# Transformer block on 8 cores: output weights and x wait for the second xT, and two w2 pieces join the loads of the last E1 phase

## Chip, cores and metric

The kernel runs as one program on the 8 cores of one Trainium2 chip. Each core works on its own 4 sequences; nothing is exchanged. The time is device time of the slowest core, in microseconds.

## The reference

x has 32 sequences of 2048 tokens of 1024 elements. The layer is

```
x = layernorm(x + attention(x))          # q, k, v projections, 8 query heads, one k/v head of 128
x = layernorm(x + moe_ffn(x))
```

- attention: q = x Wq + bq and k, v = x Wkv + bkv; a sinusoidal position term is added to q and k; scores are causal and scaled by 1/sqrt(128); the softmax is over keys; the heads' outputs are multiplied by Wo.
- moe_ffn: tokens stand in groups of 32. Wc gives 128 logits per token (32 experts x 4 sets); in each group every (expert, set) takes the token with the largest logit. W1 (1024 to 32), relu and W2 (32 to 1024) run on that token, and the result is added back to its row.

## The kernel before

**Blocks.** A core has 16 blocks of 512 tokens (4 per sequence), in four batches of 4 blocks. For each block n: K, V and Q from xT(n), which is x transposed (1024 x 512, bf16); scores, exponential and PV, head by head, in steps of two key tiles; transposes of the heads' outputs; WO (the product with wo, plus x, plus the layer norm); the gate (logits and the permutation). After the blocks of a batch an E1 phase runs (`e1_phase`): the chosen tokens are gathered for 8 chunks of 128 elements and multiplied by W1, all chunks summed in PSUM. E2 (the product with W2, in 16 pieces `w2`, each 0.5 MB) and the scatter (`unit_scatter`) follow, spread between the attention steps of the next blocks, or alone after the last batch. E2's results are stored to memory (`rp_scratch`) and read back as `rpe`, since the scatter needs them in another order.

**How the order comes about.** The kernel writes out five instruction streams before anything runs. A planner (`Prog`, line 29) keeps a clock per engine and one for all transfers (280 KB per us, plus 2 us), with costs written in the code. `segment` takes whatever the planner's clocks say can start first. Each stream is then fixed and runs in order, waiting on semaphores. `cast_any` chooses the engine of a cast by these clocks; `when_reached` puts off an issue until the planner's TensorE clock has reached the landing of what it needs. SP's stream issues most loads, POOL's those that cast f32 to bf16 on the way (xT, the weight pieces `cw`).

**The start.** Lines 332 to 353. SP loads the two halves of xT(0) in f32 (`st_x`), the pe of block 0, the four pieces of wq (`st_q`), the pe of block 1. ACT's queue loads wkv. Casts to bf16 follow: two halves of xT(0), wkv, four pieces of wq. `xT_tok[0]` is the list of the two casts; for every other block `xT_tok[n]` is a list of one load. POOL loads xT(1) (2 MB read, 1 MB written) when the second wq piece has landed. Then `load_wo` (line 355) issues on SP the four pieces of wo, each in the place where a wq piece was staged and waiting for that piece's cast, then four x tiles of block 0 (`load_x`, `xw`), wc and b2; on POOL xT(2), when the fourth wo piece has landed. The casts of wo follow by `when_reached`. xT(3) is loaded by POOL after the Q of block 0, since it takes the place of xT(0) (`xTb`).

**K.** `unit_k` (line 439) makes 8 matmuls of 128x512, one per 128 elements of x; the first waits for xT, wkv and a free bank. It is line 442 of the profile.

**The last E1 phase.** For the last batch E2 has room for all 16 w2 pieces at once (`w2e`): 0 to 6 lie where wq and others lay and are loaded after the last Q. In the phase, `extra` is a list of loads: the first is taken in the second of the eight chunks, one per chunk, so seven in all; what is left of it is issued after the last chunk. Then come pieces 13 to 15 and ten tiles `x2f`. Each chunk's w1 (1 MB) is loaded two chunks ahead, when the experts of the chunk whose place it takes are done. Pieces 13 to 15 lie where qT, kT, vS and pr were (`w2e`, QT + 8 KB on, 4 KB each). pr0 and pr1 also serve the gathers of this phase.

Of the kernel before, what the change touches and what calls it, by code (L numbers as in the profile page):

```python
# [14 lines left out]
T, NSEQ, D, H, CH = 2048, 4, 1024, 8, 8  # L15
# [114 lines left out]
def build_nc():  # L130
    nc = bass.Bass("TRN2", target_bir_lowering=False)
    P = Prog(nc)

    def ext(name, shape, dt=F32):
        return nc.dram_tensor(name, shape, dt, kind="ExternalInput").ap()
# [8 lines left out]
    dwo = ext("wo", [128, CH * 1024])  # L144
# [20 lines left out]
    o = [17 * KB]  # L165

    def at(name, shape, dtype, off):
        return nc.alloc_sbuf_tensor_at(name, shape, dtype, offset=off).ap()
# [76 lines left out]
    st_o = at("st_o", [128, 8192], F32, U)  # L245
# [19 lines left out]
    free = [None] * 8  # L265
# [3 lines left out]
    const_tok = {}  # L269
# [10 lines left out]
    xT_tok, pe_tok, xw_tok = {}, {}, {}  # L280
# [5 lines left out]
    def when_reached(toks, issue):  # L286
        pending.append((toks, issue))
# [17 lines left out]
    def pe_of(n):  # L305
        return pe_1 if n == 1 else pe_s

    def xbuf(n):
        return xTa[n] if n < 3 else xTb

    def load_xT(n, after=()):
        s, qb = divmod(n, NQB)
        src = dxT[s].rearrange("(c p) t -> p c t", p=128)[:, :, qb * 512: qb * 512 + 512]
        xT_tok[n] = [P.dma("gpsimd", xbuf(n).rearrange("p (c t) -> p c t", c=CH), src,
                           f"d_xT{n}" if n < 3 else "d_xT", [qkv_done[0 if n == 3 else n - 1]] if n > 2 else after,
                           size=2097152)]
        if n > 3:
            P.when[xT_tok[n][0]] += 10.0

    def cast_any(dst, src, after, cols):  # L320

        t0 = P.at(after)
        done = [(max(P.clock[e], t0) + 0.15 + cols * c, e)
                for e, c in (("scalar", 0.0008), ("vector", 0.00105), ("gpsimd", 0.00117))]
        cost, e = min(done)
        cost -= max(P.clock[e], t0)
        if e == "scalar":
            return P.act(lambda e: e.copy(dst, src), after, cost=cost)
        return (P.dve if e == "vector" else P.pool)(lambda e: e.tensor_copy(dst, src), after, cost=cost)


    staged = {}
# [22 lines left out]
    def load_wo():  # L355
        for i in range(4):
            sl = slice(i * 2048, i * 2048 + 2048)
            staged[f"o{i}"] = P.dma("sync", st_o[:, sl], dwo[:, sl], f"c_o{i}", [const_tok[f"wq{i}"]], size=1048576)
            when_reached([staged[f"o{i}"]], lambda i=i, sl=sl: wo_tok.append(
                cast_any(w_o[:, sl], st_o[:, sl], [staged[f"o{i}"]], 2048)))  # L360

        for t4 in range(4):
            load_x(0, t4)
        staged["c"] = P.dma("sync", st_c, dwc, "c_c")
        staged["b"] = P.dma("sync", st_b, db2, "c_b")
        load_xT(2, [staged["o3"]])

        def small():
            const_tok["wc"] = cast_any(w_c, st_c, [staged["c"]], 1024)
            const_tok["b2"] = cast_any(b2, st_b, [staged["b"]], 1024)  # L370
        when_reached(list(staged.values()), small)
# [4 lines left out]
    cast1, cast2 = [None] * 16, [None] * 16  # L376
# [16 lines left out]
    def mbank():  # L393
        b = min(ring["ids"], key=lambda i: P.at([free[i]]))
        ring["ids"].remove(b)
        ring["ids"].append(b)
        ap = (S[b // 2][:, (b % 2) * 512: (b % 2) * 512 + 512] if b < 4 else X[:, (b - 4) * 512: (b - 4) * 512 + 512])
        return b, ap
# [40 lines left out]
    def unit_k(n):  # L439
        b, ps = mbank()  # L440
        for c in range(CH):
            t = P.pe(lambda e, c=c: e.matmul(  # L442
                ps, w_kv[:, c * 256: c * 256 + 128], xbuf(n)[:, c * 512: c * 512 + 512],
                start=(c == 0), stop=(c == CH - 1)),
                xT_tok[n] + [const_tok["wkv"], free[b]] if c == 0 else (), done=(c == CH - 1), cols=512)
        free[b] = P.dve(lambda e: e.scalar_tensor_tensor(
            kT[n % 5], ps, bk, pe_of(n), ALU.add, ALU.add), [const_tok["bk"], pe_tok[n], t])
        kv_tok[n] = [free[b], None]
# [116 lines left out]
    x2b_free = {}  # L565

    def load_x(n, t4):
        s, qb = divmod(n, NQB)
        r0 = qb * 512 + t4 * 128
        xw_tok[(n, t4)] = P.dma("sync", xw[t4], dx[s, r0: r0 + 128, :], f"d_xw{t4}", [xw_free[t4]])  # L570
# [143 lines left out]
    def e1_phase(s, extra=()):  # L714

        extra = list(extra)
# [51 lines left out]
        for i in range(rounds + lag):  # L768
            if i < rounds:
                c, k, part = i // (2 * K), i % (2 * K) // 2, i % 2  # L770
# [42 lines left out]
            for i in range(2):  # L813
                load_w2(s, i)
        if s == LAST:
            for i in range(13, 16):
                w2e_free[i] = [cast2[15], x2b_free[s]]
                load_w2(s, i)
            for tl in [0, 1, 2, 3, 4, 5, 6, 7, 10, 11]:
                load_x2f(s, tl)  # L820

# [2 lines left out]
    def w2_buf(s, rr):  # L824
        return w2s[rr % 2] if s < LAST else w2e[rr]

    def load_w2(s, rr):
        after = [cast2[15], w2_free[rr % 2], w1_done[s]] if s < LAST else w2e_free[rr]
        w2_tok[(s, rr)] = P.dma("sync", w2_buf(s, rr), cw2[rr], f"d_w2{rr % 2}" if s < LAST else f"d_w2e{rr}", after)

    w2e_free = {}
# [64 lines left out]
    def load_x2f(s, tt):  # L896
        i = tt if s == LAST else tt % 4
        n = BATCHES[s][tt // 4]
        sq, t16 = n // NQB, n % NQB * 4 + tt % 4
        if tt < 4 or s < LAST:  # L900
            after = [x2f_free[i], w2_free[0], w2_free[1], w1_done[s]]
        elif tt in (8, 9):
            after = [at_free[NB - 1]]
        else:
            after = [x2b_free[s]]
        x2f_tok[(s, tt)] = P.dma("sync", x2l[i], dx2[sq, t16 * 128: t16 * 128 + 128, :],
                                 f"d_x2f{i}", [spill_tok[(sq, t16)]] + after)
# [205 lines left out]

    casts = [(0.4 + 3.2 * i / 32, i) for i in range(32)]
    unit_k(0)
    unit_v(0)
    for h in range(8):
        unit_q(0, h)
    load_wo()
    ring["ids"] = [6, 7]  # L1120
    for s, blocks in enumerate([range(0, 5), range(5, 9), range(9, 13), range(13, 16)]):
        segment(blocks)
        if s == LAST:
            break
        drain(["FFN"])
        drain(["GATE"])
        if s == 0:
            assert not casts
            flush(True)
            cast_over += wo_tok + [const_tok["wkv"], const_tok["wc"], const_tok["b2"]]  # L1130
            load_w1(0)
            load_w1(1)
        flush(True)
        e1_phase(s)
    flush()
    ring["ids"] = list(range(8))
    for i in [7, 8]:
        w2e_free[i] = [cast2[15], pv_tok["t"]]
    add_block(NB)
    drain(["T", "WO", "GATE", "FFN"])  # L1140
    flush(True)
    for i in range(9, 13):
        w2e_free[i] = [cast2[15], at_free[NB - 1]]
    extra = [(load_w2, i) for i in range(7, 13)] + [(load_x2f, tt) for tt in (8, 9)]
    e1_phase(LAST, extra)
    add_block(NB + 1)
    drain(["FFN"])
# [92 lines left out]
```

How the kernel before makes its waits and increments, by code:

```python
    def run(self, name, e):  # L101
        for build, need, sig, n in self.streams[name]:
            if build is None:
                for s, v in need:
                    e.wait_ge(self.sem[s], v)
                continue
            for s, v in need[:-1]:
                e.wait_ge(self.sem[s], v)
            i = build(e)
            if need:
                s, v = need[-1]
                i.wait_op(self.sem[s], v, "sem-ge")
            if sig is not None:
                i.then_inc(self.sem[sig], n)
```

## Time and profile before

| | us |
|---|---|
| median of 3 timed runs (1845.06 to 1848.81) | 1847.6 |
| the profiled execution | 1832.81 |
| its span on the slowest core (core 3) | 1831.2 |
| spans of all cores | 1809.7 to 1831.2 |
| PE busy, 85% of the span | 1562.0 |
| DVE, 62% | 1142.5 |
| ACT, 54% | 988.0 |
| POOL, 29% | 522.9 |

The profile is of one execution, on its slowest core. PE is TensorE's matmuls, PEld its weight loads, DVE VectorE, ACT ScalarE, POOL GpSimd, SP the queue that issues transfers. Busy time is an average over stages; which stage waits for what stands in the chain of waits and the timeline.

### The profile page before, as it was taken

Reading aid. Unit: us, or ns where it says so; the run is one execution under the profiler, and the core shown is the slowest. Engines: PE = TensorE matmul, PEld = TensorE weight load, DVE = VectorE, ACT = ScalarE, POOL = GpSimd, SP = SyncE. Lnnn points to the kernel's source line nnn. Section 1 sums busy time; section 2 is a strip of 40 time slices with the busy share of each in tenths; the row PEclk is TensorE's granted clock in tenths of the full one; section 3 lists DMA queues with packets and bytes.
Section 4 is the critical chain, followed back from the end, with each engine's and each line's share of the span. In section 5 each row is a group of like instructions: output and inputs, shape, how many; then the busy total and the mean of one; then the engine's idle time right before and its main releaser. Section 6 shows DMA issues by size and latency. Waiting matters only on the chain.

```text
span 1831.2 us, 36386 instructions; the slowest of 8 cores (1809.7 to 1831.2 us)
## 1 busy us (share of the span) xinstructions
PE 1562.0 (85%) x15296; PEld 830.7 (45%) x15296; DVE 1142.5 (62%) x2300; ACT 988.0 (54%) x1417; POOL 522.9 (29%) x907
## 2 busy tenths in 40 slices
PE   4699999989988989889997998989997999777633
PEld 2355666534644545434553644533553556323200
DVE  1456544687654665887654574788555566777745
ACT  3445657467765636356774834447674757146500
POOL 1143140302103062721303053540301224730046
PEclk9899999999999999999999999999999999988855
DMA  8999882435557498943737598964556669868997
GB/s 255 194 156 138 147 157 46 119 122 152 197 154 243 163 279 291 286 167 121 221 139 213 180 261 288 273 218 156 148 179 185 221 205 354 281 242 292 342 284 301
DMA packets 120965, 383.18 MB, mean 209 GB/s; under 512 B 10000, under 2 KB 29488, under 8 KB 107616
## 3 DMA queue, kind: packets, MB, share of 16 engines
q1 hardware_dynamic: 84096, 282.10, 47.4%
q0 software_dynamic: 36560, 97.70, 22.7%
q8 instruction: 120, 1.97, 0.4%
q10 hardware_dynamic: 144, 1.05, 0.2%
q14 instruction: 45, 0.37, 0.1%
HBM read 281.19 MB, written 148.90 MB: 235 GB/s over the span
## 4 chain that ended last, share of the span: by engine, by line
PE 63%; DMA 18%; DVE 11%; ACT 4%; POOL 2%; issue 2%; SPq 1%; POOLq 0%; DVEq 0%; ACTq 0%
PE X L520 12%; PE X L417 10%; PE S L492 10%; PE X L595 9%; PE X L735 7%; DMA xTb<-xT 5%; DMA rp_scratch<-rpn 4%; PE X L853 3%; DMA rpe<-rp_scratch 3%; PE S L759 3%; DVE pTn L539 3%; DMA xT<-xT 2%; PE X L442 2%; ACT pr L499 2%; PE X L454 2%
## 5 line engine op out<-in xcount | busy, mean ns | idle before, releaser
L499 ACT ACTIVATE pr<-S 128x1024 bf16<-128x1024 f32 (+2 forms) x640 | 564.1, 903 | 330.7 <-PE S L492 324.3
L520 PE MATMUL X<-vS,pr 128*128 128x129 bf16 x4352 | 363.3, 220 | 24.8 <-DVE pTn L539 23.0
L520 PEld LDWEIGHTS X<-vS,pr 128*128 128x128 bf16 x4352 | 285.8, 98 | 146.3 <-DVE pTn L539 53.2
L492 PE MATMUL S<-qT,kT 128*128 128x512 bf16 (+3 forms) x1280 | 341.7, 348 | 7.9 <-DVE e1tmp L785 5.4
L404 ACT CAST rpn<-X 128x512 bf16<-128x512 f32 x280 | 162.4, 591 | 152.0 <-PE X L853 117.9
L595 PE MATMUL X<-w_o,atT 128*128 128x512 bf16 x992 | 235.2, 385 | 9.6 <-ACT rpn L404 6.9
L417 PE MATMUL X<-xTb,w_q 128*128 128x512 bf16 x864 | 204.5, 383 | 5.9 <-ACT atT L404 1.6
L404 ACT CAST gq<-X 128x512 bf16<-128x512 f32 x270 | 153.5, 589 | 91.1 <-PE X L735 71.3
L405 DVE CAST gq<-X 128x512 bf16<-128x512 f32 x242 | 164.3, 690 | 29.7 <-PE S L759 10.7
L424 DVE SCALAR_TENSOR_TENSOR qT<-X,bq_s,pe_s 128x512 bf16<-128x512 f32 x116 | 86.9, 749 | 119.2 <-PE X L417 119.1
L853 PE MATMUL X<-w2s,inr 128*128 128x512 bf16 x384 | 135.7, 381 | 28.2 <-DVE xw L602 10.6
L507 DVE TENSOR_TENSOR pr<-pr,tri_s 128x256 bf16<-128x256 bf16 x256 | 86.5, 338 | 107.6 <-ACT pr L499 104.9
L595 PEld LDWEIGHTS X<-w_o,atT 128*128 128x128 bf16 x992 | 95.1, 99 | 121.2 <-ACT rpn L404 10.9
L602 DVE TENSOR_TENSOR xw<-xw,X 128x512 f32<-128x512 f32 x124 | 84.6, 682 | 98.3 <-PE X L595 97.7
L405 DVE CAST rpn<-X 128x512 bf16<-128x512 f32 x168 | 113.7, 687 | 51.1 <-PE X L853 27.6
L579 POOL TENSOR_SCALAR rsd<-bag 128x1 f32<-128x1 f32 x128 | 29.1, 227 | 391.8 <-DVE bag L578 366.5
L95 POOL DMA_DIRECT2D xTb<-xT x13 | 12.0, 922 | 413.5 <-PE X L853 218.8
L417 PEld LDWEIGHTS X<-xTb,w_q 128*128 128x128 bf16 x864 | 81.5, 98 | 98.5 <-issue 3.4
L492 PEld LDWEIGHTS S<-qT,kT 128*128 128x128 bf16 x1280 | 102.9, 98 | 46.1 <-DVE e1tmp L785 8.0
L539 DVE TENSOR_TENSOR pTn<-X,rc 128x256 bf16<-128x256 f32 x256 | 108.7, 425 | 8.8
L574 DVE BATCH_NORM_STATS2 bst<-xw 128x6 f32<-128x512 f32 x136 | 94.5, 695 | 7.0
L735 PE MATMUL X<-pmd,x2b 128*128 128x512 bf16 x256 | 81.8, 405 | 10.5 <-DVE x2T L636 5.9
(137 smaller groups left out, 1948.2 us busy)
## 6 DMA issues: line engine op xcount, KB each, us to landing
rp_scratch<-rpn SPq DMA_DIRECT2D x128, 512.0 KB, 5.6
rpe<-rp_scratch SPq DMA_DIRECT2D x56, 1024.0 KB, 11.8
xw<-x SPq DMA_DIRECT2D x64, 512.0 KB, 6.2
w1s<-cw SPq DMA_DIRECT2D x32, 1024.0 KB, 5.6
x_scratch<-xw POOLq DMA_DIRECT2D x60, 512.0 KB, 6.9
x2f<-x_scratch SPq DMA_DIRECT2D x52, 512.0 KB, 8.0
y<-x2f POOLq DMA_DIRECT2D x52, 512.0 KB, 8.9
w2s<-cw SPq DMA_DIRECT2D x48, 512.0 KB, 4.7
```

The source lines that it names most:

```text
L404: return P.act(lambda e: e.copy(dst, src), after, cost=act_cost)
L405: return P.dve(lambda e: e.tensor_copy(dst, src), after, cost=dve_cost)
L417: t = P.pe(lambda e, c=c: e.matmul(ps, w_q[:, c * 1024 + h * 128: c * 1024 + h * 128 + 128], xbuf(n)[:, c * 512: c * 512 + 512], start=(c ...
L424: free[b] = P.dve(lambda e: e.scalar_tensor_tensor(slot, ps, bq[:, h: h + 1], pe_of(n), ALU.add, ALU.add), [const_tok["bq"], pe_tok[n], ol ...
L492: t = P.pe(lambda e, kc=kc, q0=q0, col=col, w=w, slot=slot: e.matmul(S[sl][:, col: col + w], kT[slot][:, (kc % 4) * 128: (kc % 4) * 128 + ...
L499: ex = P.act(lambda e: e.activation(out=pr[pl][:, 0: width], in_=S[sl][:, 0: width], func=AF.Exp, bias=-CSHIFT, scale=SCALE), [pr_free[pl] ...
L520: t = P.pe(lambda e, kc=kc, q0=q0, col=col, sub=sub, c0=c0, slot=slot: e.matmul(PV[sub // 2][:, c0: c0 + 129], pr[pl][:, col + sub * 128 - ...
L539: rc_free[hb] = P.dve(lambda e, hb=hb: e.tensor_tensor(view(pTn[slot], hb * 256, (128, 2), (1, 128)), view(PV[hb], 0, (132, 2), (1, 128)), ...
L574: t = P.dve(lambda e: e.bn_stats(bst[stat][:, half * 6: half * 6 + 6], buf[:, half * 512: half * 512 + 512]), [tok] if half else [tok, sta ...
L595: t = P.pe(lambda e, h=h: e.matmul(ps, atT[:, h * 512 + t4 * 128: h * 512 + t4 * 128 + 128], w_o[:, h * 1024 + half * 512: h * 1024 + half ...
L735: done[j] = P.pe(lambda e, j=j, tt=tt: e.matmul(X[:, j * 512: j * 512 + 512], x2b[:, tt * 1024 + c * 128: tt * 1024 + c * 128 + 128], oper ...
L853: t = P.pe(lambda e: e.matmul(ps, inr[:, (q * 2 + hf) * 128: (q * 2 + hf) * 128 + 128], w2[:, ql * 1024 + dh * 512: ql * 1024 + dh * 512 + ...
```

## The change

Three edits.

1. The four wo pieces wait for xT(1) too. SP's stream runs in order, so the x tiles of block 0, wc, b2 and what follows are issued behind them.
2. K waits for the first entry of `xT_tok[n]` at its first matmul and for the last entry at its fifth.
3. In the last E1 phase w2 pieces 13 and 14 wait for the last PV and not for the last gather, and stand in `extra` behind piece 12, ahead of the two `x2f` tiles. Piece 15 is issued as before.

```diff
     def load_wo():
         for i in range(4):
             sl = slice(i * 2048, i * 2048 + 2048)
-            staged[f"o{i}"] = P.dma("sync", st_o[:, sl], dwo[:, sl], f"c_o{i}", [const_tok[f"wq{i}"]], size=1048576)
+            staged[f"o{i}"] = P.dma("sync", st_o[:, sl], dwo[:, sl], f"c_o{i}", [const_tok[f"wq{i}"]] + xT_tok[1],
+                                    size=1048576)
...
             t = P.pe(lambda e, c=c: e.matmul(
                 ps, w_kv[:, c * 256: c * 256 + 128], xbuf(n)[:, c * 512: c * 512 + 512],
                 start=(c == 0), stop=(c == CH - 1)),
-                xT_tok[n] + [const_tok["wkv"], free[b]] if c == 0 else (), done=(c == CH - 1), cols=512)
+                [xT_tok[n][0], const_tok["wkv"], free[b]] if c == 0 else [xT_tok[n][-1]] if c == 4 else (),
+                done=(c == CH - 1), cols=512)
...
         if s == LAST:
-            for i in range(13, 16):
-                w2e_free[i] = [cast2[15], x2b_free[s]]
-                load_w2(s, i)
+            w2e_free[15] = [cast2[15], x2b_free[s]]
+            load_w2(s, 15)
...
-    for i in [7, 8]:
+    for i in [7, 8, 13, 14]:
         w2e_free[i] = [cast2[15], pv_tok["t"]]
...
-    extra = [(load_w2, i) for i in range(7, 13)] + [(load_x2f, tt) for tt in (8, 9)]
+    extra = [(load_w2, i) for i in (7, 8, 9, 10, 11, 12, 13, 14)] + [(load_x2f, tt) for tt in (8, 9)]
     e1_phase(LAST, extra)
```

## Rows read from the trace of the kernel before

**Rows 1.** First line of the page; spans and granted clock, core 7.

```profile
span 1831.2 us, 36386 instructions; the slowest of 8 cores (1809.7 to 1831.2 us)
...
core 7: 1828.5 us, clock 0.949
```

**Rows 2.** The page's chain of waits, shares of the span.

```profile
PE 63%; DMA 18%; DVE 11%; ACT 4%; POOL 2%; issue 2%; SPq 1%; POOLq 0%; DVEq 0%; ACTq 0%
```

**Rows 3.** The chain in order of time, 0 to 130 us: start, us, what.

```profile
28.63 31.29 DMA xT<-xT
```

**Rows 4.** Timeline, 0 to 75 us, core 3: start, us, instruction, idle before.

```profile
18.90 1.89 ACT L328 CAST w_kv<-st_kv 128x2048 bf16<-128x2048 f32 x1
...
20.85 3.60 PE L442 MATMUL S<-xTb,w_kv 128*128 128x512 bf16 x8 [20.85 <-ACT w_kv L328]
...
28.51 10.75 SPq L95 DMA_DIRECT2D st_o<-wo  x4
...
37.01 1.90 ACT L328 CAST w_q<-st_q 128x2048 bf16<-128x2048 f32 x1 [1.98 <-DMA st_q<-wq]
...
48.50 0.39 PE L554 MATMUL X<-ident_s,pTn 128*128 128x128 bf16 x4
...
59.97 3.60 PE L442 MATMUL X<-xT,w_kv 128*128 128x512 bf16 x8 [11.08 <-DMA xT<-xT]
...
65.81 1.89 ACT L328 CAST w_o<-st_o 128x2048 bf16<-128x2048 f32 x1
...
72.47 1.91 ACT L328 CAST w_o<-st_o 128x2048 bf16<-128x2048 f32 x1
```

**Rows 5.** Queue shares (packets, MB, engines): 31-33.1, 33.1-37, 55-60, 65-70 us.

```profile
q0 software_dynamic: 63, 0.06, 23.7%
...
q0 software_dynamic: 178, 0.18, 31.8%
...
q1 hardware_dynamic: 455, 1.61, 97.5%
...
q0 software_dynamic: 640, 0.65, 96.6%
```

**Rows 6.** Waits of PE on core 7, 40 to 80 us: total, times, longest.

```profile
PE X L442 <- DMA xT<-xT: 9.1, 1, 9.1
```

**Rows 7.** Stretches of core 3: length, busy by engine, PEclk, DMA share, GB/s.

```profile
60.00:64.00 4.00, 4.00 (x13) 1.73 (x14) 0.40 (x1) 0.08 (x1) 0.00 (x0) 0.50 1.07 221
64.00:70.00 6.00, 5.49 (x59) 3.61 (x58) 3.93 (x13) 4.58 (x5) 0.00 (x0) 0.86 1.10 158
```

**Rows 8.** Chain at 95.91 and 114.22, POOL's timeline, landing of xTb's load.

```profile
95.91 1.73 PE X L595 x8
...
114.22 1.90 PE X L442 x8
...
101.55 0.24 POOL L579 TENSOR_SCALAR rsd<-bag 128x1 f32<-128x1 f32 x1 [2.70 <-DVE bag L578]
...
xTb<-xT POOLq DMA_DIRECT2D x1, 1024.0 KB, 27.7
```

**Rows 9.** Last phase: SP's timeline, chain, SP's queue shares in 1669-1672, 1672-1675.

```profile
1666.89 0.91 SPq L95 DMA_DIRECT2D x2l<-x_scratch  x2
...
1672.45 1.98 SPq L95 DMA_DIRECT2D w2e<-cw  x3
...
1666.53 6.79 DMA w1s<-cw
...
1687.55 15.86 DMA rp_scratch<-rpn
...
q1 hardware_dynamic: 151, 1.04, 98.8%
...
q1 hardware_dynamic: 247, 0.90, 95.4%
```

**Rows 10.** Waits of all engines for transfers, 700 to 1550 us.

```profile
PE X L442 <- DMA xTb<-xT: 8.5, 2, 7.4
```

## The prediction, made before the changed kernel ran

> **What bounds the kernel now.** I read the spans of the cores first, then the page's chain of waits, then, since the edits touch two places only, the chain, the timeline and the queue shares of the first 75 us and of the last E1 phase.
>
> The cores' spans [rows 1] run from 1809.7 to 1831.2 us. Core 3 ends last, core 7 2.7 us earlier; the execution took 1832.8 us, 1.6 us more than the longest span. The three timed runs have a median of 1847.6 us, 14.8 us above the profiled one. I make the sum on the profiled execution and subtract it from the median. By engine the chain [rows 2] is 63% PE, 18% DMA and 11% DVE, so a stall of PE that is removed early should shorten the whole, unless a transfer is next.
>
> In the first 60 us the chain's longest piece [rows 3] is a transfer: the second xT (block 1, 2 MB read, cast to 1 MB by POOL's software queue), issued at 28.63 and landing 31.29 us later. Eight K matmuls follow at 59.97. In the timeline [rows 4] PE finished the last transposes before them at 48.50 + 0.39 = 48.9 us and then stood for 11.08 us. The four wo pieces (4 MB) are issued from 28.51 to 39.3 in front of the x tiles, and they hold the DMA engines while xT1 crawls. In the queue shares [rows 5] the software queue had 31.8% of the engines from 33.1 to 37; nearly alone, in 65 to 70, it has 96.6%. So this stage is bound by DMA bandwidth and by who gets it.
>
> **Edit 1: wo (and, behind it on SP, the x tiles, wc, b2 and the pe of block 2) waits for xT1.** When does xT1 land now? Until 37 us the rivals of xT1 are the last wq pieces, already issued; q3's cast starts at 37.01 [rows 4]. Packets of xT1 are 1 KB written: 63 by 33.1 and 178 more by 37 [rows 5], so 241 of 1024. Left: 783 packets, 0.80 MB. Nearly alone, the software queue moved 640 packets in 5 us, 128 per us, so 6.1 us. A transfer lands with the slowest of the 16 engines, so I stretch 6.1 by a fifth, which is my choice, to 7.3: xT1 lands at about 44.5. Bounds: 43 without the lag; at worst the queue only doubles its old pace (178 packets in 3.9 us, 46 per us, twice that 91), and lands at 37 + 8.6 x 1.2 + 1 = 48.3. Both are before 48.9, where PE arrives. The stall goes whole: 11.08 us. On core 7, which could end last next, it was 9.1 us [rows 6].
>
> The clock comes on top. In 60 to 64 it was granted at 0.50 (1.2 GHz) and in 64 to 70 at 0.86 [rows 7]. The eight K matmuls took 3.60 us; the same eight for block 2 took 1.90 at full clock [rows 8]: 1.70 us back. The rest at half clock (0.14 / 0.5 x 6 = 1.7 us, at most half of that lost) I take at 0.4. Bounds 0 (if PE's short pauses before 49 let the clock fall anyway) and 2.5; I take 2.1. Sum: 11.1 + 2.1 = **13.2 us** on core 3. By the same rows core 7 would end at 1828.5 - 9.1 - 2.1 = 1817.3, core 3 at 1818.0: core 3 stays last and the 13.2 stands.
>
> What is late next? SP is blocked until xT1 lands; behind o0 are o1 to o3, four xw, wc, b2, pe. With xT1 at 44.5 and SP's queue moving 1.61 MB in 5 us when it has 97.5% of the engines [rows 5], a piece of 1.05 MB takes 3.3 us, and the first has some 2 us of start: the pieces land at 49.8, 53.1, 56.4 and 59.7. Their casts stand in ACT's stream, and ACT runs in order, with the exponentials of PE's steps behind them. Shifted by 13.2 us, the second and the last of them [rows 4] come up at 52.6 and 59.3: late by 0.5 and 0.4 us, not added up, since one wait absorbs the next. But the order is written by the planner, whose own landing times of the four pieces move by 2.0 us (it moves 1 MB in 3.75 us: xT1's end at 36.6 instead of o's start there), so the casts are placed about 2 us later in the work, at 54.6 and 61.3. Then none waits. Bounds 0 and 0.5; I take 0. The first cast stood ahead of the stall; if it stays there, ACT stands beside the K matmuls on PE until 49.8 and costs nothing.
>
> The xw tiles are wanted by WO's first group, 95.91 - 13.2 = 82.7 [rows 8]; 2 MB behind 59.7 are there by 70 even at two thirds of the rate. wc and b2 are cast by POOL; they land last of SP's, at 70 to 75, and may hold POOL till then, but behind them stand only casts of weight pieces through DMA until the first statistics, 101.55 - 13.2 = 88.4 [rows 8]. xT2's load on POOL waits for o3, so for 59.7. The xTb load issued right behind it took 27.7 [rows 8]; 59.7 + 27.7 = 87.4, wanted at 114.22 - 13.2 = 101. What is moved on SP and POOL thus has 12 us or more to spare, at a price of 0.
>
> The Trainium skill ("DMA: Bandwidth & Descriptors", section "Issuing engines are not separate DMA queues") speaks against the edit: transfers of all issuing engines run on the same 16 DMA engines and interleave, so the order changes and the work does not. The trace agrees with that half: in 65 to 70 the software queue gets nearly all of the engines once SP's has little left, and not before. By it the gain would be given back at the first consumer of a moved transfer, which is rival A.
>
> **Edit 2: K begun on half an xT.** For block 0 both halves are cast on ACT, and wkv's cast comes after them on ACT, at 18.90 [rows 4]; K starts at 20.85, released by it. The wait for wkv covers the second half on the same engine's semaphore. For all other blocks the list has one entry, so first and last are one. Price 0. If the order of the casts were another, the bound would be the 1.9 us of one cast; it isn't touched.
>
> **Edit 3: w2 pieces 13 and 14 among the loads of the last E1 phase.** The phase has eight chunks, and from the second on each takes one entry: seven. Pieces 7 to 12 fill six, as before; the seventh was x2f 8, issued right behind the last w1 with x2f 9 after it (1666.89) [rows 9], and is now piece 13; 14, x2f 8 and 9 follow at once. So 1 MB more enters the queue at about 1668 and not at 1672.45, where 13 to 15 waited for the last gather. This brings something only where the engines would be idle between. They were busy 98.8% of 1669 to 1672 and 95.4% of 1672 to 1675 by SP's queue alone [rows 9]: 3 x 0.012 + 3 x 0.046 = 0.2 us. Against it, the last w1, on the chain with 6.79 us to landing, has four loads behind it, not two, which it may have to share with. Bounds: 1 MB at the 0.90 MB in 3 us of 1672 to 1675 is 3.3 us, gained if all of it went, lost if all of it came ahead of the last w1's end. I take 0, by the busy shares.
>
> **The rivals.** A: *the wo pieces become the wait.* For it: ACT runs in order, and the engines that were full to 60 us are full still. If xT1 lands at 48 instead of 44.5 and SP's queue moves a piece in 4.2 us, o3 lands at 48 + 2 + 16.8 = 66.8, against its place at 61.3 in ACT: 5.5 us back, gain 7.7, time 1839.9. Against it: SP's queue moved 1.61 MB in 5 us when it had the engines. B: *edit 3 gives its bound as well:* the first store waits 15.86 us behind the queued loads [rows 9], for it; the full queue from 1669, against it. 1847.6 - 13.2 - 3.3 = 1831.1. C: *the gain doesn't reach the end:* 13 us are lost again at a later wait for a transfer, time 1847.6. Against it: the waits from 75 to 400 us name no transfer for any engine. D, the slower side: *the written order or the cores' overlap changes so that xTb loads come late.* Place: K of a later block, which waits until the load that followed the last Q is in. One such wait cost 7.4 us [rows 10]. It decides from three more of these on: 1847.6 - 13.2 + 22.2 = 1856.6; with two it is level. For it: the planner recomputes everything from the shifted landings; against it: the shift is 2 us in one block, and the planner's clocks can meet again by block 1.
>
> **How the numbers follow.** Likeliest, 0.68: 1847.6 - 13.2 = 1834.4, its own range 1831 to 1839 (clock 0 to 2.5, stall 9.1 to 11.1, spread of the three runs 1845.1 to 1848.8). A 0.12, of which 0.02 within the bound; B 0.07; C 0.06; D 0.07. About 0.2% (3.7 us) is what a measurement can tell from no change. Faster 0.68 + 0.10 + 0.07 = 0.85; same 0.02 + 0.06 = 0.08; slower 0.07. The range 1829 to 1844 leaves out C, D and the worst of A.
>
> **What would show it.** The xT1 load lands by 49; K of block 1 starts within 0.5 us of the transposes, near 49, and takes 1.9 us; the granted clock has no 0.50 slice there; xT2's load is issued near 60; ACT shows no wait for st_o above 1 us. In the last phase two w2 loads follow the last w1 and the first store still takes over 14 us. Wrong if K of block 1 still waits over 3 us, if a wait for st_o over 3 us appears on ACT, or if K of block 2 comes less than 10 us earlier than 114.2.

## The result, and the profile after

The changed kernel took 1836.6 us (median of 20 runs), the kernel before 1850.2 us on the same chips; the ratio is 0.9932, with a 95% interval of 0.9916 to 0.9949 (runs in which one die had a lower clock are left out of it). That is a gain of 0.68%, or 12.6 us, where 13.2 were forecast; the two medians, which take in all 20 runs, differ by 13.6. Two more comparisons of the same kernel, each on a single chip, gave 0.9927 [0.9896, 0.9957] and 0.9924 [0.9895, 0.9952].

The profiled executions alone would have hidden it. The page's first line and the spans of two cores, after:

```profile
span 1833.2 us, 36120 instructions; the slowest of 8 cores (1795.7 to 1833.2 us)
...
core 2: 1833.2 us, clock 0.948
core 3: 1806.2 us, clock 0.952
```

The slowest core has 1833.2 us against 1831.2 [rows 1], but the mean of the eight spans fell from 1822.1 to 1815.0 us. In the two further comparisons, over all the runs that the ratios rest on, this mean fell by 12.4 and 13.2 us. Why the slowest core says so little in one execution stands in the last section.

The timeline of core 2 (start, length, instruction, idle before), after; line 443 is K, 442 before:

```profile
21.85 3.60 PE L443 MATMUL S<-xTb,w_kv 128*128 128x512 bf16 x8 [21.85 <-ACT w_kv L328]
...
39.06 1.90 ACT L328 CAST w_q<-st_q 128x2048 bf16<-128x2048 f32 x1 [6.38 <-DMA st_q<-wq]
...
42.87 2.78 SPq L95 DMA_DIRECT2D st_o<-wo  x4
...
50.54 0.39 PE L556 MATMUL X<-ident_s,pTn 128*128 128x128 bf16 x4
50.77 0.33 PE L494 MATMUL S<-qT,kT 128*128 128x256 bf16 x2
50.93 1.89 PE L443 MATMUL X<-xT,w_kv 128*128 128x512 bf16 x8
...
51.52 1.89 ACT L328 CAST w_o<-st_o 128x2048 bf16<-128x2048 f32 x1
...
61.24 0.89 POOL L95 DMA_DIRECT2D xT<-xT  x1 [32.86 <-DMA st_o<-wo]
```

Against [rows 4]: K of block 1 follows the transposes at once, with no idle time printed, and takes 1.89 us and not 3.60. The wo pieces are issued at 42.87, when the second xT has landed; before at 28.51. Two score matmuls now stand ahead of K: the planner placed K two matmuls later, and the first wo cast behind K, for its own landing times had moved.

The queue shares of the same core in 33.1 to 37 us (packets, MB, share of the engines), after:

```profile
q0 software_dynamic: 576, 0.59, 105.5%
q1 hardware_dynamic: 51, 0.07, 9.7%
```

576 packets of xT1 in 3.9 us, where core 3 had 178 [rows 5]: 148 per us. And stretches of core 2 with the clock (third number from the end), after:

```profile
49.00:52.00 3.00, 2.06 (x19) 1.28 (x19) 2.03 (x8) 1.79 (x3) 0.00 (x0) 1.00 0.99 218
52.00:60.00 8.00, 6.87 (x76) 4.80 (x76) 5.05 (x14) 4.92 (x5) 0.00 (x0) 1.00 0.99 304
60.00:64.00 4.00, 3.00 (x22) 1.43 (x19) 1.80 (x8) 4.00 (x5) 2.76 (x4) 1.00 0.96 352
```

The clock stays at 1.00 where it was 0.50 [rows 7]. K of block 2 comes here:

```profile
103.42 1.90 PE L443 MATMUL X<-xT,w_kv 128*128 128x512 bf16 x8
```

Over the eight cores, K of block 1 started at a mean of 60.4 us before and at 49.2 after, K of block 2 at 115.1 and 101.8: 13.3 us, 11.2 of it ahead of K of block 1 and 2.1 between the two. Counted from K of block 0, which began 0.7 us later in the execution after, it is 14.0 us.

### The profile page after: what moved, and what is told of

Read it like the earlier page. It is cut to its first block, busy times and chain, and to the rows that moved or that the text cites. A ratio compares the mean times of both kernels' runs of the same rounds, so it can differ in the third digit from the quotient of the medians.

```text
span 1833.2 us, 36120 instructions; the slowest of 8 cores (1795.7 to 1833.2 us)
## 1 busy us (share of the span) xinstructions
PE 1535.1 (84%) x15030; PEld 831.1 (45%) x15296; DVE 1138.6 (62%) x2302; ACT 986.9 (54%) x1416; POOL 523.0 (29%) x906
## 4 chain that ended last, share of the span: by engine, by line
PE 59%; DMA 18%; DVE 10%; ACT 5%; issue 4%; POOL 2%; SPq 2%; POOLq 0%; another core or an unknown queue 0%; DVEq 0%; ACTq 0%
PE X L522 11%; PE X L418 10%; PE S L494 9%; PE X L597 7%; PE X L737 7%; DMA xTb<-xT 5%; DMA rp_scratch<-rpn 5%; DMA rpe<-rp_scratch 4%; PE X L854 3%; PE S L761 3%; ACT pr L501 3%; DVE pTn L541 2%; SPq L95 2%; PE X L456 1%; DMA y<-x2f 1%
## 5 line engine op out<-in xcount | busy, mean ns | idle before, releaser
L494 PE MATMUL S<-qT,kT 128*128 128x512 bf16 (+3 forms) x1188 | 321.3, 345 | 12.3 <-DVE e1tmp L787 4.7
L597 PE MATMUL X<-w_o,atT 128*128 128x512 bf16 x969 | 231.2, 383 | 9.5 <-ACT rpn L405 5.5
L854 PE MATMUL X<-w2s,inr 128*128 128x512 bf16 x358 | 128.2, 382 | 33.2 <-ACT rpn L405 11.0
L509 DVE TENSOR_TENSOR pr<-pr,tri_s 128x256 bf16<-128x256 bf16 x256 | 83.2, 326 | 107.8 <-ACT pr L501 105.4
L604 DVE TENSOR_TENSOR xw<-xw,X 128x512 f32<-128x512 f32 x124 | 84.5, 681 | 100.9 <-PE X L597 98.3
L761 PEld LDWEIGHTS S<-gq,w1s 128*32 128x32 bf16 x4096 | 45.4, 96 | 104.4 <-issue 99.0
```

The source lines that it names most:

```text
L494: t = P.pe(lambda e, kc=kc, q0=q0, col=col, w=w, slot=slot: e.matmul(S[sl][:, col: col + w], kT[slot][:, (kc % 4) * 128: (kc % 4) * 128 + ...
L597: t = P.pe(lambda e, h=h: e.matmul(ps, atT[:, h * 512 + t4 * 128: h * 512 + t4 * 128 + 128], w_o[:, h * 1024 + half * 512: h * 1024 + half ...
L761: t = P.pe(lambda e, qq=qq, b=b, es=es: e.matmul(S[r // 2][b * 32: b * 32 + 32, (r % 2) * 512 + qq * G: (r % 2) * 512 + qq * G + G], w1s[c ...
L854: t = P.pe(lambda e: e.matmul(ps, inr[:, (q * 2 + hf) * 128: (q * 2 + hf) * 128 + 128], w2[:, ql * 1024 + dh * 512: ql * 1024 + dh * 512 + ...
```

## The experiments

One table for all of them, read from the timelines of all eight cores of each profiled execution; all but the ratio are means over the eight cores, in us. K0, K1 and K2 are the starts of K of blocks 0, 1 and 2, "the end" is the end of the core's span, and "K1 wait" is PE's wait for xT1 ahead of K of block 1. The e kernels ran on one chip, the f kernels on a second and the g kernels on a third, each against the kernel before on the same chip; "the same, again" is the change on the second and on the third. Below the first row of the change, a ratio rests on 3 to 12 runs of the kernel and 7 to 20 of the kernel before.

| kernel | xT1, issue to landing | last wq cast after K0 | K1 after K0 | K1 wait | K2 after K1 | K2 to the end | ratio to before |
|---|---|---|---|---|---|---|---|
| before | 33.5 | 15.7 | 39.9 | 12.1 | 54.7 | 1707.0 | |
| change | 14.6 | 15.8 | 28.1 | 0 | 52.6 | 1713.3 | 0.9932 |
| the same, again | 14.5 | 14.8 | 27.0 | 0 | 52.6 | 1708.2 | 0.9927 |
| the same, again | 14.6 | 15.5 | 28.5 | 0 | 52.5 | 1711.5 | 0.9924 |
| e1 first edit alone | 15.3 | 16.2 | 28.7 | 0 | 52.5 | 1709.8 | 0.9907 |
| e2 the other two alone | 32.0 | 16.6 | 38.7 | 9.3 | 54.7 | 1710.3 | 0.9976 |
| e3 planner told, no wait | 31.8 | 16.4 | 39.2 | 10.3 | 54.2 | 1708.2 | 0.9974 |
| e4 wait, planner not told | 14.1 | 14.7 | 27.2 | 0 | 52.2 | 1709.5 | 0.9896 |
| f2 half of wo waits | 20.8 | 16.0 | 28.7 | 0.3 | 52.5 | 1704.2 | none |
| f3 loads of the last phase at once | 14.3 | 14.7 | 27.1 | 0 | 52.5 | 1709.2 | 0.9920 |
| f4 xT1 after the third wq piece | 10.8 | 12.2 | 25.7 | 0 | 53.1 | 1703.1 | 0.9914 |
| g1 f4 and e4 | 9.6 | 12.3 | 25.8 | 0 | 53.2 | 1711.0 | 0.9919 |
| g2 xT1 after the fourth | 9.5 | 12.5 | 26.3 | 0 | 53.5 | 1709.7 | 0.9927 |
| g3 K0 on a half | 14.2 | 18.5 | 31.2 | 0 | 52.7 | 1710.1 | 0.9908 |

**e1: the first edit alone.** Before, with

```diff
-[const_tok[f"wq{i}"]], size=1048576)
+[const_tok[f"wq{i}"]] + xT_tok[1], size=1048576)
```

> Only the first edit: the four wo pieces wait for the second xT. Theory 1 (the whole gain is the stall of PE ahead of the second block's K, removed): ratio to before 0.993, 0.991 to 0.995, as for the whole change; K of block 1 starts near 47 to 50 us in the span on every core, without a wait for a transfer, and takes 1.9 us. Theory 2 (a third or more of the gain comes from the two w2 pieces): ratio 0.996 or above.

Measured: 0.9907 [0.9874, 0.9940]. Waits for xT1: none on any core. The whole gain is there without the other two edits, as far as ratios from two chips can be compared.

**e2: the other two alone.** The change with that line as before.

> The first edit undone, the other two kept (K on half an xT, and w2 pieces 13 and 14 in the list of the last E1 phase). The five instruction streams are those of before but for the place of these two loads on SP. Theory 1: ratio 1.000, within 0.2%; K of block 0 starts when the cast of wkv ends, as before. Theory 2: 0.997 or below. A third: the four loads behind the last w1 delay it, the phase from the third w1 load to the last gather gets longer by 1 us or more (before 36.6 to 38.7 us by core), ratio 1.001.

Measured: 0.9976 [0.9953, 0.9998]. The timeline of core 0 has the stall as it was; core 5 alone had none:

```profile
19.45 1.89 ACT L328 CAST w_kv<-st_kv 128x2048 bf16<-128x2048 f32 x1
...
60.08 2.31 PE L442 MATMUL X<-xT,w_kv 128*128 128x512 bf16 x5 [11.77 <-DMA xT<-xT]
```

0.24% is at the edge of what the comparison can tell, and just over the 0.2% that I had allowed. e3, on the same chip against the same runs of before, has nothing of these two edits and gives much the same, 0.26%, so I do not put it down to them; where the 0.25% comes from isn't shown. A third of the gain from the w2 pieces, theory 2, is not seen: e1 without them is not behind the change.

**e3 and e4: the order apart from the wait.** `dma` got two lists of tokens, one that only the planner's clock sees (`told`) and one that only the stream waits for (`untold`).

```diff
+start = max(self.clock[eng], self.at(after), self.at(told))     # in put
+for tok in list(after) + list(untold):                          # in put, the waits
...
-[const_tok[f"wq{i}"]], size=1048576)
+[const_tok[f"wq{i}"]], size=1048576, told=xT_tok[1])            # e3
+[const_tok[f"wq{i}"]], size=1048576, untold=xT_tok[1])          # e4
```

> The planner is told that wo waits for the second xT, so the streams are exactly those of the first edit (K of block 1 two score matmuls later, the casts of wo one to two steps later, b2's cast on ACT, two copies of atT on DVE), but no wait is put into SP's stream: the loads are issued as before. Theory 1 (the wait moves the transfer): the stall of 9 to 15 us ahead of K of block 1 is still there, ratio 1.000 within 0.2%. Rival (the new order makes the gain): ratio 0.997 or below.

> The reverse: SP waits for the second xT before the wo pieces, but the planner isn't told, so all streams are in the order of before. Theory 1: ratio 0.993 to 0.995; the stall ahead of K of block 1 is gone, ACT waits up to 2 us for the first wo piece and up to 1 us for the others, since its casts stand one to two steps earlier. Rival (the order matters): 0.997 or above, with waits of ACT for wo pieces above 3 us.

Measured: e3 0.9974 [0.9952, 0.9997], e4 0.9896 [0.9855, 0.9937]. Waits of PE on core 7 of e3 (total, times, longest), and core 1 of e4 at its K of block 1:

```profile
PE X L443 <- DMA xT<-xT: 7.6, 1, 7.6
```

```profile
43.23 3.22 SPq L95 DMA_DIRECT2D st_o<-wo  x4
50.74 1.89 ACT L328 CAST w_o<-st_o 128x2048 bf16<-128x2048 f32 x1
...
51.65 1.89 PE L443 MATMUL X<-xT,w_kv 128*128 128x512 bf16 x8
```

With the new order and no wait the stall stays; with the wait and the old order it is gone. So the wait does it. The order alone (e3) stands 0.26% below before, with an interval that just leaves out 1.000, where I had allowed 0.2%; but beside the wait the old order isn't worse than the new one (e4 0.9896, e1 0.9907), so no gain is shown for the order. In the mean of the eight spans over the same runs, e1 is 13.5 us below before, e4 15.2, e2 1.3 and e3 2.4. ACT's waits for wo pieces were 0.8 us in total per core in e4 and 0.6 in the change. One wait in e4, 2.7 us on core 6, was longer than the 2 us I had expected at most.

**f2: half of wo waits.**

```diff
+[const_tok[f"wq{i}"]] + (xT_tok[1] if i >= 2 else []), size=1048576)
```

> Only the third and fourth wo piece wait for the second xT; the first two are issued as before; all streams in the order of before. Theory 1a (the DMA engines are shared, and xT1 is late by the bytes that run beside it): with 2 MB beside it and not 4 MB plus x tiles, xT1 lands near 50 us, PE waits 1 to 4 us ahead of K of block 1 (0 with the full wait, 9 to 15 before), ratio 0.993 to 0.996. Theory 1b (any wo load in flight holds it back by the same share of the engines until it ends): landing at 55 us or later, wait 6 us or more, ratio 0.997 or above.

Measured: xT1 lands 19.9 to 22.4 us after its issue, at 43 to 50 us. Two cores wait, core 6 like this:

```profile
44.56 3.05 PE L443 MATMUL X<-xT,w_kv 128*128 128x512 bf16 x8 [1.26 <-DMA xT<-xT]
```

Two MB fewer beside it save 12.7 of the 18.9 us that the full wait saves. Theory 1a holds and 1b is out, by the eight cores of one execution; the wait of PE was smaller than I expected (0 to 1.3 us, not 1 to 4). Only one timed run could be compared (1822.9 us, before 1839.3), so there is no ratio.

**f4, g1, g2: xT1 and the wq pieces.** The line `load_xT(1, [staged["q1"]])` reads `staged["q2"]` in f4 and g1 and `staged["q3"]` in g2: the load of xT1 waits for the third or the fourth wq piece.

> The whole change, and POOL loads the second xT when the third wq piece has landed and not the second. xT1 and the last wq pieces share the engines from 31 us on; this gives wq the engines first. If wq is what PE waits for now: the last wq cast starts 1 to 3 us earlier in its distance to K of block 0, PE comes to K of block 1 as much earlier and xT1, 13 to 15 us from issue to landing, is just there: gain of 1 to 2 us over the whole change. If xT1 becomes the bound again: a wait of 1 to 4 us ahead of K of block 1 and a ratio 0.001 to 0.002 above the whole change.

> SP waits for the second xT before wo (streams in the order of before, planner not told, the two w2 pieces as before), and POOL loads the second xT after the third wq piece. The two gains of the earlier runs together. Expected if they add: K of block 1 starts 25 to 26 us after K of block 0 on every core (26 to 31 with the wait alone, 35 to 44 before), ratio 0.988 to 0.992. Rival (xT1 now comes too late, since K of block 1 stands two score matmuls earlier in this order): a wait for it of 1 us or more on half of the cores, ratio as for the whole change or above.

> The same with the second xT behind the fourth wq piece, so that no wq piece shares the engines with it. It takes 9 to 12 us from its issue when next to nothing runs beside it. If wq's pieces still lost time to it: casts of wq end another 0 to 1 us earlier. Against it: issue near 33 to 34 us, landing at 43 to 46, PE is there at 45 to 46: a wait of 0 to 2 us. Theory: no better than behind the third piece, 0 to 1.5 us worse in the distance of the two K.

Measured: 0.9914 [0.9882, 0.9947], 0.9919 [0.9892, 0.9946], 0.9927 [0.9898, 0.9955]. Core 2 of f4:

```profile
32.99 1.90 ACT L328 CAST w_q<-st_q 128x2048 bf16<-128x2048 f32 x1 [1.33 <-DMA st_q<-wq]
...
46.34 1.89 PE L443 MATMUL X<-xT,w_kv 128*128 128x512 bf16 x8
```

The last wq cast starts 12.2 to 12.5 us after K of block 0 and not 15 to 16. Against K of block 0, K of block 1 comes 1.3 (f4), 2.7 (g1) and 2.2 us (g2) earlier than in the change on the same chip. So in the change PE runs behind the wq pieces and no longer behind xT1. I expected g2 to wait for xT1; it lands 9.5 us after its issue and PE never waits, but K comes no earlier than in g1. What the table's column "K2 after K1" adds is that here rival A begins (the wo pieces become the wait): ACT's waits for wo pieces grow from 0.6 us per core in the change to 1.5 (f4, g1) and 2.8 (g2). The four cores of g2 on which ACT waits 3.9 to 6.0 us take 53.6 to 57.5 us from K of block 1 to K of block 2, the other four 51.0 to 52.6. In the time of the slowest core the gain lies within the intervals: f4 is 0.0013 below the change on its chip, g1 0.0005 on its own. In the mean of the eight spans, which scatters by 0.6 to 2.3 us from run to run, f4 is 2.7 us below the change on its chip, g1 3.2 and g2 2.6 on theirs, but g3 (next), from which I expected no gain, is 1.6 below as well. So a gain of 1 to 3 us is likely and not shown.

**g3: K of block 0 on a half.** The cast of wkv is put between the two halves' casts (the planner gives the second half to DVE).

> The whole change with the cast of wkv between those of the two halves of xT(0), so that K of block 0 really can begin on one half. If K of block 0 isn't on the path (the wq pieces are, as I hold): K starts 2 to 4 us earlier, but the first Q matmuls start where the first wq cast ends, as before, and K of block 1 is not earlier; ratio as for the whole change within 0.1%. Rival (the half would have been worth its 1.9 to 3 us if it had acted): the first Q and all behind it come 2 us or more earlier against the transfers.

Measured: 0.9908 [0.9884, 0.9932]. K of block 0 starts at a mean of 17.1 us and not 20.4 to 21.1, and the first Q at 25.6 instead of 26.2 to 26.8. Core 2:

```profile
16.63 3.60 PE L446 MATMUL S<-xTb,w_kv 128*128 128x512 bf16 x8 [16.63 <-ACT w_kv L328]
17.01 1.23 DVE L329 CAST xTb<-st_x 128x2048 bf16<-128x2048 f32 x1 [15.69 <-DMA st_x<-xT]
...
24.99 1.90 ACT L328 CAST w_q<-st_q 128x2048 bf16<-128x2048 f32 x1 [8.41 <-DMA st_q<-wq]
...
48.84 1.89 PE L446 MATMUL X<-xT,w_kv 128*128 128x512 bf16 x8
```

ACT stands 8.41 us for the first wq piece in between. K of block 0 is 3.3 us or more earlier, but the first Q only 0.6 to 1.2, and K of block 1 is at 48.2 on the mean, against 47.3 to 49.2 in the three executions of the change. The ratio is 0.0016 below that of the change on the same chip, where I had allowed 0.001, and within both intervals. Acting or not, the half is off the path.

**f3: the loads of the last phase at once.**

```diff
-                    if c and extra:
+                    while c and extra:
...
-pr[i // 2][:, i % 2 * 512: i % 2 * 512 + 512] for i in range(4)]
+pr[1 + i // 2][:, i % 2 * 512: i % 2 * 512 + 512] for i in range(4)]
...
-extra = [(load_w2, i) for i in (7, 8, 9, 10, 11, 12, 13, 14)] + [(load_x2f, tt) for tt in (8, 9)]
+extra = [(load_w2, i) for i in (7, 8, 9, 10, 11, 12, 13, 14, 15)] + [(load_x2f, tt) for tt in (8, 9)]
```

> The whole change, and in the last E1 phase the list of loads is issued at once behind the second w1, in the 10 us before the phase in which the engines are idle, and not one per chunk; piece 15 joins it (the gather's operands go to pr1 and pr2 and not to pr0 and pr1, so that its place is free). If the stage after the phase is bound by the bytes queued ahead of the first stores: 1.5 MB of w2 and 1 MB of x2f no longer stand there, 2.5 MB at 0.35 MB per us are 7 us; the time from the last gather to the first rpe load falls from 71 to 77 us by core to 65 to 70, ratio to before 0.987 to 0.990. Rival (the full engines keep the total, as I forecast for the two pieces of the change, or the stores are bound by something else): below 2 us, ratio as for the whole change.

Measured: 0.9920 [0.9891, 0.9950], the change 0.9927 on the same chip. SP's timeline of core 6 shows the edit at work, and the change's (core 2) beside it:

```profile
1604.57 6.25 SPq L95 DMA_DIRECT2D w2e<-cw  x9
1610.87 5.17 SPq L95 DMA_DIRECT2D x2l<-x_scratch  x2
1635.77 32.09 SPq L95 DMA_DIRECT2D w1s<-cw  x6
1675.89 2.42 SPq L95 DMA_DIRECT2D x2f<-x_scratch  x4
```

```profile
1667.18 0.32 SPq L95 DMA_DIRECT2D w1s<-cw  x1
1667.55 1.63 SPq L95 DMA_DIRECT2D w2e<-cw  x2
1669.22 1.71 SPq L95 DMA_DIRECT2D x2l<-x_scratch  x2
1673.65 0.32 SPq L95 DMA_DIRECT2D w2e<-cw  x1
```

From the first `e1tmp` of the phase's end (a somewhat later start than the last gather of the expectation) to the first rpe load it took 65.9 to 75.8 us by core, mean 69.2; in the change on the same chip 66.9 to 75.6, mean 70.0. From the same `e1tmp` to the end of the span it is 151.1 and 151.3 us. 2.5 MB less in front of the stores brought 0.8 us and not 7: the expectation fell, and the rival stands.

## Why the prediction was right

- **The stall goes whole: right.** No PE wait for xT1 is left on any core of any kernel with the full wait. Predicted landing 44.5; on core 2 it is 27.46 + 15.4 = 42.9. The rate was 148 packets per us, where I took 128 from a stretch in which SP's queue still had 12.5% of the engines. e3 and e4 show that it is the wait that does it, f2 that the bytes beside xT1 set its time.
- **The sum, 11.1 + 2.1: right in both terms, and helped by luck.** Measured 11.2 ahead of K of block 1 and 2.1 behind it (means of eight cores). The second is the clock's: K took 1.89 and not 3.60, which is 1.7 of it. But the 11.1 was the stall of core 3 alone, and the mean of the eight was 12.1; and some of the gain, 1.0 us on the mean, is lost again in block 3, which the sum put at 0 (rival D below). The two errors are of one size and opposite.
- **Edit 2 at 0: right**, by e2, and by g3 for a second reason that I did not give: even a K that begins earlier waits for wq.
- **Edit 3 at 0: right in size, the reason incomplete.** I held that the engines were full from 1669 us on, so that moving the loads by a few us frees nothing. f3 moved them by 60 us, into a stretch in which the engines of the change were busy for 0.24 of the time (core 2, 1620 to 1634), and it brought next to nothing either. In f3 they were busy for 0.74 of 1620 to 1636 (core 6). So the bytes queued ahead of the first stores aren't what sets the length of that stage. The longest store of a core takes 13.1 to 16.0 us in the change and 13.9 to 15.9 before. What sets the length stays open; no run took the stores or their ring of three places apart.
- **No wait behind the moved loads: right in size, but not a price of 0.** I had named a wait of ACT above 1 us for a wo piece as a sign against me, and there are two, 2.0 us on core 1 and 1.5 on core 4. ACT's waits for wo pieces sum to 0.6 us per core, 2.6 at most. Waits of ACT on core 1, 44 to 80 us:

```profile
ACT w_o L328 <- DMA st_o<-wo: 2.6, 2, 2.0
ACT b_s L328 <- DMA st_b<-b: 1.4, 1, 1.4
```

  The second line is a wait that I had not foreseen: I held that b2 is cast by POOL, but in the order that the planner wrote for the change ACT casts it, and waits 0.9 to 2.3 us for it on three cores. These waits cost little: from K of block 1 to K of block 2 cores 1 and 4 take 52.9 us, the other six 52.3 to 52.5. xT2 is issued at 61.24 on core 2 where I had 59.7, and K of block 2 doesn't wait for it on any core.
- **PE's arrival at 48.9: right on the mean, and not looked behind.** On core 2 K starts at 50.93, the mean is 49.2. The wq pieces still share the engines with xT1: f4, g1 and g2 take that away and bring K forward by 1.3 to 2.7 us. I had treated the rivalry of wq and xT1 as the same in both kernels, which it is (the last wq cast is 15.7 and 15.8 us behind K of block 0), but not as the next bound, which it is too.
- **Rival D, xTb loads that come late: real, an effect of the change, and small.** The xTb load ahead of K of block 4 takes 11 to 16 us from issue to landing on the 24 cores of before, e2 and e3, and 18 to 32 on the 24 cores of the change's three executions. Core 1 in 168 to 252 us, before and after, and two of the waits there after (on the load of an x tile, and on xTb's):

```profile
xTb<-xT POOLq DMA_DIRECT2D x1, 1024.0 KB, 12.9
```

```profile
xTb<-xT POOLq DMA_DIRECT2D x1, 1024.0 KB, 32.2
DVE xw L604 <- DMA xw<-x: 6.2, 1, 6.2
252.09 1.89 PE L443 MATMUL X<-xTb,w_kv 128*128 128x512 bf16 x8 [0.82 <-DMA xTb<-xT]
```

  The transfer engines were busy for 0.66 to 0.85 of 190 to 240 us on those 24 cores without the wait, and for 0.95 to 1.01 on the 24 with it; e1, e4, f3, f4 and g1 show the same as the change (0.94 to 1.01). From K of block 3 to K of block 4 it takes 81.7 to 82.0 us on each core without the wait. In the change it takes 81.7 to 87.1, with means of 83.1, 82.1 and 83.2, so 0.3 to 1.4 us of the 13.3 are given back there; in the other kernels with a wait before wo the means are 81.8 to 82.9. My reading is that PE comes 13 us earlier to a stretch in which the same bytes (x tiles, xTb, the weight pieces that POOL's queue casts) now have no room to spare; no run holds these loads back. Behind block 4 nothing can be told: K2 to the end is 1707.0, 1710.3 and 1708.2 us in before, e2 and e3, 1708.2 to 1713.3 in the change's three executions, and 1703.1 to 1711.0 in the other kernels with a wait.

The Trainium skill ("DMA: Bandwidth & Descriptors", section "Issuing engines are not separate DMA queues") says that transfers of all issuing engines run on the same 16 DMA engines and interleave; so the work is the same and only its order changes. The trace agrees: after xT1 SP's queue, with the wo pieces and the x tiles, has 98.3% of the engines of core 2 in 52 to 60 us. It cost little there, since on core 2 the last wo cast ends at 65.5 us and the first WO starts at 84.9; what was given back, was given back in block 3.

## What to carry to other kernels

When a stage is bound by transfers, look for the one that an engine stands waiting for and ask what was issued beside it but is wanted later. One wait on a load's landing, put on the loads that have time, gives it the engines; half of those loads held back may already do (f2, one execution). The stall's price is more than its length where it lets TensorE's clock fall: 1.7 us of K on top of 11.1 here. Then follow the bytes further than their first consumer: here the engines stayed full until block 4, where up to 1.4 us of the gain was lost again on the mean of eight cores.

A gain at the start that is sure in every core's timeline can be invisible in the span of one execution's slowest core. Compare the same event on all cores, take the mean of the cores' spans beside the slowest one, and time many runs.

## What the runs showed of the chip

The cores of a pair (0 and 1, 2 and 3, and so on) do not end together, and which of them is late changes from kernel to kernel and run to run. Spans in g2:

```profile
core 0: 1797.2 us, clock 0.949
core 1: 1828.0 us, clock 0.947
core 2: 1826.4 us, clock 0.950
core 3: 1782.9 us, clock 0.954
```

The sums of the four pairs are 3625.2, 3609.3, 3620.9 and 3623.7 us, within 0.5%, while the two of a pair differ by 31 to 44 us. The 113 runs of which this document compares the spans show the same trade. Taken within each kernel, the spans of the two cores of a pair run against each other, with correlations of -0.83 to -0.91 for the four pairs; for cores of different pairs they lie between -0.28 and 0.25. Early on there is little of it. From K of block 2 to K of block 3 all eight cores of g2 take 64.8 us, from there to K of block 4 81.7 to 83.6, and then 84.2 to 84.4. Later the late core of a pair waits for what the other doesn't. Waits of PE on core 1 and on core 0 of g2, 200 to 1560 us:

```profile
PE X L443 <- DMA xTb<-xT: 15.1, 3, 7.5
```

```profile
PE X L443 <- DMA xTb<-xT: 3.7, 3, 1.5
```

These waits are 11.4 of the 30.8 us between the two. So a part of the slowest core's time is its neighbour's gain. The profile of before [rows 1] was one in which the pairs differed by 8 to 22 us only, 12.4 on the mean, the least of the 113 runs, whose mean is 28.8; its slowest core was 9.1 us above the mean of the eight, where the others had 13 to 33. On the mean of the 113 runs the slowest core is 20 us above the mean of the eight. So 10 to 11 of the 14.8 us between the profiled 1832.8 and the median of 1847.6 come from this. That the two share something on the way to memory is my reading of it; no run here left one core of a pair idle, so it isn't shown.
